# Gated sum by an accumulating DMA, rounding constants in bf16, and a reordered pipeline in a gated cross-attention and fp8 layer block

## The edit

`ec` becomes 16 bits wide: VectorE masks the upper 16-bit word of each f32 element and makes the constant in bf16; GpSimd and VectorE add and subtract it in that type. The addition of the gated output to `x1` is issued by GpSimd as an accumulating DMA between two tiles in SBUF; the store and the next user of `gy` wait for one semaphore per place of the group. GpSimd's slots are written out for all tiles. The order of the steps changes in the prologue and in the slot of each engine.

```diff
-        ec = sb("ec", [P, R2, D], I32)
+        ec = sb("ec", [P, R2, D], U16)
-        fin_done = sem("fin_done")
+        summed = [sem(f"summed{r}") for r in range(R4)]
+        def wait_summed(eng, t):
+            if not t.static() or t.number() >= 0:
+                eng.wait_ge(summed[t.place], 16 * (t.group + 1))
+        def upper(ap):
+            return ap.bitcast(U16).rearrange("p (c two) -> p c two", two=2)[:, :, 1]
...
# round_weight; w_add_magic, add_magic and rounded in the same way
-            eng.tensor_tensor(qb[:, w % R2, :], w_rows[:, w, :], ec[:, w % R2, :].bitcast(F32),
+            eng.tensor_tensor(qb[:, w % R2, :], w_rows[:, w, :], ec[:, w % R2, :].bitcast(BF16),
                               ALU.subtract).then_inc(w_q_done, 1)
...
# magic; w_magic in the same way
-                dve.tensor_scalar(ec[:, r, :], xv[:, r, :].bitcast(I32), EXPONENT_BITS, None,
+                dve.tensor_scalar(ec[:, r, :], upper(xv[:, r, :]), EXPONENT_BITS >> 16, None,
                                   ALU.bitwise_and).then_inc(e_done, 1)
                 dve.wait_ge(e_done, count(t))
-                dve.tensor_scalar(ec[:, r, :].bitcast(F32), ec[:, r, :].bitcast(F32), ROUND_MUL, ROUND_MIN,
+                dve.tensor_scalar(ec[:, r, :].bitcast(BF16), ec[:, r, :].bitcast(BF16), ROUND_MUL, ROUND_MIN,
                                   ALU.mult, ALU.max).then_inc(c_done, 1)
...
# gated_sum, GpSimd
                 pool.wait_ge(gy_done, count(t))
-                pool.tensor_tensor(x1[:, t.place, :], x1[:, t.place, :], gy[:, t.place % R2, :],
-                                   ALU.add).then_inc(fin_done, 1)
+                pool.dma_start(x1[:, t.place, :], gy[:, t.place % R2, :], accum_op=ALU.add).then_inc(summed[t.place], 16)
...
# GpSimd's slot, whole
             def slot(k, live):
+                if live(-2):
+                    dequantise(k.plus(-2))
+                if live(0):
+                    rstd_x(k)
                 if live(-1):
+                    rstd_x1(k.plus(-1))
                     add_magic(k.plus(-1))
-                if live(2):
-                    rstd_x(k.plus(2))
-                if live(-1):
-                    dequantise(k.plus(-1))
-                if live(0):
-                    rstd_x1(k)
                 if live(-3):
                     gated_sum(k.plus(-3))
-            slots(pool, slot)
+            fixed_slots(slot, LOOP0)
...
# ScalarE's slot
             def slot(k, live):
+                if live(0):
+                    scores_rows(k)
+                if live(1):
+                    x_cols(k.plus(1))
                 if live(-1):
                     centre(k.plus(-1))
                     squares(k.plus(-1))
...
                 if live(-1):
                     scale_tile(k.plus(-1))
+                if live(-3):
+                    layer_half(k.plus(-3), 0)
                 if live(0):
                     mix_cols(k)
-                if live(1):
-                    scores_rows(k.plus(1))
                 if live(-3):
-                    layer_half(k.plus(-3), 0)
                     layer_half(k.plus(-3), 1)
                     gated(k.plus(-3))
-                if live(2):
-                    x_cols(k.plus(2))
...
# TensorE's slot, whole
             def slot(k, live):
-                if live(2):
-                    turn_x(k.plus(2))
+                if live(0):
+                    turn_choice(k)
+                if live(1):
+                    scores(k.plus(1))
                 if live(0):
                     mix_sets(k)
                 if live(-2):
                     layer(k.plus(-2), 0, 0)
+                    layer(k.plus(-2), 0, 1)
+                    layer(k.plus(-2), 0, 2)
                 if live(1):
                     turn_scores(k.plus(1))
                 if live(-2):
-                    layer(k.plus(-2), 0, 1)
-                    layer(k.plus(-2), 0, 2)
-                if live(2):
-                    scores(k.plus(2))
-                if live(-2):
                     layer(k.plus(-2), 1, 0)
                     layer(k.plus(-2), 1, 1)
-                if live(1):
-                    turn_choice(k.plus(1))
+                if live(3):
+                    turn_x(k.plus(3))
                 if live(-2):
                     layer(k.plus(-2), 1, 2)
...
# VectorE's slot, whole
             def slot(k, live):
-                if live(-2):
-                    softmax(k.plus(-2))
-                if live(-3):
-                    magic(k.plus(-3))
                 if live(-2):
                     add_sets(k.plus(-2))
                 if live(-3):
                     rounded(k.plus(-3))
+                if live(-2):
+                    variance(k.plus(-2))
+                    tile_maxima(k.plus(-2))
                 if live(-1):
                     top_two(k.plus(-1))
                 if live(-2):
-                    variance(k.plus(-2))
-                if live(1):
-                    x_stats(k.plus(1))
-                if live(-2):
-                    tile_maxima(k.plus(-2))
                     tile_scales(k.plus(-2))
                 if live(-1):
                     choice(k.plus(-1))
                 if live(-3):
                     low(k.plus(-3))
+                if live(-2):
+                    magic(k.plus(-2))
+                if live(1):
+                    x_stats(k.plus(1))
+                if live(-1):
+                    softmax(k.plus(-1))
```

More of the change, by code:

```diff
@@ L29 @@
 I32 = mybir.dt.int32
+U16 = mybir.dt.uint16
 U32 = mybir.dt.uint32
@@ L419, in store @@
                 else:
-                    sp.wait_ge(fin_done, count(t))
+                    sp.wait_ge(summed[t.place], 16 * (t.group + 1))
                     sp.dma_start(out[t.place, bass.ds(row_of(t), P), :],
                                  x1[:, t.place, :]).then_inc(out_stored[t.place], 16)
+            turn_w_high(0)
             turn_w_low(0)
-            turn_w_high(0)
+            turn_w_high(1)
+            turn_w_high(2)
+            reload(first(0))
             turn_w_low(1)
-            turn_w_high(1)
             turn_w_low(2)
-            turn_w_high(2)
             turn_w_high(3)
             turn_w_low(3)
-            reload(first(0))
             turn_w_high(4)
+            reload(first(1))
             turn_w_low(4)
             turn_w_high(5)
-            reload(first(1))
             turn_w_low(5)
+            turn_w_low(6)
             turn_w_high(6)
-            turn_w_low(6)
             turn_w_low(7)
@@ L446, in _ @@
             turn_high(first(1))
+            reload(first(2))
             turn_low(first(1))
-            reload(first(2))
+            store(first(0))
             turn_high(first(2))
-            store(first(0))
             reload(first(3))
@@ L455, in slot @@
                     turn_low(k.plus(-2))
+                if live(-1):
+                    turn_high(k.plus(-1))
                 if live(0):
                     reload(k)
-                if live(-1):
-                    turn_high(k.plus(-1))
                 if live(-3):
@@ L474, in w_add_magic @@
                 pool.wait_ge(w_c_done, w + 1)
-                pool.tensor_tensor(w_rows[:, w, :], w_rows[:, w, :], ec[:, w % R2, :].bitcast(F32),
+                pool.tensor_tensor(w_rows[:, w, :], w_rows[:, w, :], ec[:, w % R2, :].bitcast(BF16),
                                    ALU.add).then_inc(w_t_done, 1)
@@ L526, in add_magic @@
                 pool.wait_ge(c_done, count(t))
-                pool.tensor_tensor(xv[:, r, :], xv[:, r, :], ec[:, r, :].bitcast(F32), ALU.add).then_inc(t_done, 1)
+                pool.tensor_tensor(xv[:, r, :], xv[:, r, :], ec[:, r, :].bitcast(BF16), ALU.add).then_inc(t_done, 1)
             def dequantise(t):
@@ L556, in _ @@
             w_add_magic(0)
+            w_rounded(0)
             w_add_magic(1)
-            w_rounded(0)
+            w_add_magic(2)
             w_rounded(1)
             w_dequantise(0)
-            w_add_magic(2)
             w_rounded(2)
@@ L565, in _ @@
             w_dequantise(2)
+            rstd_x(first(1))
             w_rounded(3)
             w_add_magic(4)
-            rstd_x(first(1))
+            rstd_x(first(2))
+            w_add_magic(5)
             w_rounded(4)
-            w_add_magic(5)
-            rstd_x(first(2))
             w_add_magic(6)
-            rstd_x1(first(0))
             w_dequantise(4)
-            w_add_magic(7)
             w_rounded(6)
             w_dequantise(6)
-            rstd_x1(first(1))
+            rstd_x1(first(0))
+            w_add_magic(7)
             w_rounded(7)
@@ L582, in _ @@
             rstd_x(first(3))
+            rstd_x1(first(1))
             add_magic(first(1))
             dequantise(first(1))
-            rstd_x(first(4))
             rstd_x1(first(2))
-            rstd_x(first(5))
             add_magic(first(2))
-            dequantise(first(2))
-            rstd_x1(first(3))
             gated_sum(first(0))
```

(142 more changed lines are left out.)

## What the kernel has to compute

```python
x = x + tanh(g_xattn) * xattn(layernorm(x), ctx, router, W_q, b_q, itok)
x = x + tanh(g_ffn) * ffn(layernorm(x), weight)

def xattn(tokens, sets, router, W_q, b_q, token_to_sets):
    q = tokens @ W_q.T + b_q
    scores = (q @ router.T) / sqrt(D)            # 64 sets
    scores = where(set is one of the token's 4 candidates, scores, -inf)
    keep the two largest, softmax over them, weighted sum of those two sets

def ffn(x, weight):
    xd = per token and block of 128: fp8_e4m3(x * 448 / amax) * amax / 448
    wd = per block of 128 x 128:     fp8_e4m3(w * 448 / amax) * amax / 448
    return (xd @ wd.T).astype(bfloat16)
```

## Where the time went without the edit

| | |
|---|---|
| median of 3 runs | 533.62 us (532.29 to 533.71) |
| profiled execution: time, span | 532.08 us, 530.3 us |
| TensorE (PE) busy | 472.1 us, 89% |
| VectorE (DVE) busy | 413.4 us, 78% |
| ScalarE (ACT) busy | 346.0 us, 65% |
| GpSimd (POOL) busy | 302.4 us, 57% |
| chain that ended last | PE 74%, DVE 10%, POOL 8%, issue 3%, ACT 2%, DMA 2% |

### Its profile

How to read it: one execution, slowest core, us unless ns; L and a number is a source line. 1 busy time by engine, 2 the same in 40 slices (tenths; PEclk the granted TensorE clock), 3 DMA queues, 4 the chain that set the end, 5 groups by cost and what they waited for, 6 DMA issues and landing times.

```text
span 530.3 us, 8367 instructions
## 1 busy us (share of the span) xinstructions
PE 472.1 (89%) x2580; PEld 238.0 (45%) x2580; DVE 413.4 (78%) x930; ACT 346.0 (65%) x718; POOL 302.4 (57%) x196
## 2 busy tenths in 40 slices
PE   1855431999999999999999999999999999999986
PEld 1253311444555544555555545555544455544333
DVE  3699989788878778877887778788888778788731
ACT  1575973667777776677666677666666766666641
POOL 6577985455555555555555555555555555555541
PEclk9965755799999999999999999999999999999999
DMA  8962456435435444444334444444443344323332
GB/s 294 409 190 46 93 110 124 66 85 164 120 109 118 119 119 119 119 119 116 104 104 112 117 119 119 119 119 119 119 117 111 111 116 119 81 66 88 84 88 91
DMA packets 97782, 64.47 MB, mean 122 GB/s; under 512 B 86812, under 2 KB 86820, under 8 KB 97764
## 3 DMA queue, kind: packets, MB, share of 16 engines
q1 hardware_dynamic: 96624, 63.98, 44.3%
q10 hardware_dynamic: 1140, 0.28, 0.3%
HBM read 26.50 MB, written 16.78 MB: 82 GB/s over the span
## 4 chain that ended last, share of the span: by engine, by line
PE 74%; DVE 10%; POOL 8%; issue 3%; ACT 2%; DMA 2%; DVEq 0%; ACTq 0%; POOLq 0%
PE psF L955 56%; PE psM L937 6%; PE psG L908 5%; PE psX L897 4%; POOL w_rows L475 2%; DVE amax L1208 2%; DVE lo L1103 1%; POOL xv L527 1%; POOL qb L341 1%; DMA r_rows<-in_L_xattn_desc_router 1%; ACT xv L614 1%; POOL xv L533 1%; DVE ec L1223 1%; POOL w_rows L485 1%; DVE qb L1236 1%
## 5 line engine op out<-in xcount | busy, mean ns | idle before, releaser
L955 PE MATMUL psF<-wt,late 128*128 128x512 f16 x1536 | 348.1, 380 | 2.0 <-ACT ob L699 1.9
L955 PEld LDWEIGHTS psF<-wt,late 128*128 128x128 f16 x1536 | 145.9, 98 | 189.7 <-issue 29.3
L527 POOL TENSOR_TENSOR xv<-xv,ec 128x1024 f32<-128x1024 f32 x32 | 75.4, 2356 | 142.9 <-DVE ec L1226 142.9
L614 ACT ACTIVATE xv<-xv,up 128x128 f32<-128x128 f32 x256 | 78.2, 388 | 61.8 <-DVE up L1214 61.8
L533 POOL TENSOR_TENSOR xv<-qb,down 128x1024 f32<-128x1024 bf16 x32 | 61.6, 1925 | 51.9 <-DVE qb L1236 51.9
L1182 DVE SCALAR_TENSOR_TENSOR late<-psM,prob,xs 128x1024 f32<-128x1024 f32 x32 | 41.1, 1284 | 50.1 <-PE psM L937 50.0
L540 POOL TENSOR_TENSOR late<-late 128x1024 f32<-128x1024 f32 x31 | 73.0, 2354 | 3.8 <-ACT late L709 3.8
L693 ACT ACTIVATE hi<-xv 128x1024 f16<-128x1024 f32 x32 | 33.8, 1057 | 37.9 <-POOL xv L533 37.9
L699 ACT ACTIVATE ob<-psF,pow 128x512 bf16<-128x512 f32 x64 | 43.1, 680 | 20.6 <-PE psF L955 20.6
L672 ACT ACTIVATE xv<-late,negm 128x1024 f32<-128x1024 f32 x32 | 36.8, 1149 | 26.1 <-DVE negm L1187 26.1
L897 PE MATMUL psX<-ident,xs 128*128 128x128 f32 x256 | 36.9, 292 | 10.8 <-DMA xs<-in_x 9.4
(11 more groups left out here) (94 smaller groups left out, 477.7 us busy)
## 6 DMA issues: line engine op xcount, KB each, us to landing
xs<-in_x SPq DMA_DIRECT2D x32, 512.0 KB, 3.3
out_x<-late SPq DMA_DIRECT2D x31, 512.0 KB, 2.8
w_rows<-in_L_ffn_weight SPq DMA_DIRECT2D x8, 512.0 KB, 11.8
late<-in_L_xattn_W_q SPq DMA_DIRECT2D x4, 1024.0 KB, 13.1
sets<-in_ctx SPq DMA_DIRECT2D x2, 512.0 KB, 18.0
late<-hi SPq DMA_TRANSPOSE x32, 3.1
late<-lo SPq DMA_TRANSPOSE x32, 3.1
out_x<-late SPq DMA_DIRECT2D x2, 256.0 KB, 2.0
```

Source lines behind the costliest of these rows:

```text
L527: pool.tensor_tensor(xv[:, r, :], xv[:, r, :], ec[:, r, :].bitcast(F32), ALU.add).then_inc(t_done, 1)
L614: ins = act.activation(dst[:, fs], src[:, fs], ACT.Copy, scale=cols[:, f:f + 1])
L955: mm = pe.matmul(psF[h][:], rows[:, r, k, :], wt[:, w, k, h * HALF:(h + 1) * HALF], start=(part == 0 and k == 0), stop=(part == 2 and k == ...
```

## On the chip

The kernel now needs 1.2% less time.

The kernel after the change takes 526.61 us (median of 4 runs, 526.12 to 527.22) against 533.5 us before. The ratio is 0.988, with a 95% interval of 0.9861 to 0.99, so it is 6.9 us less.

The account below looks back on a forecast made before the run. TensorE was taken to set the pace between 148 and 484 us, so only the start could move: 533.6 - 3.7 us from bf16 constants, all else zero, gave 530.0 us, range 521.0 to 538.0.

Parts of the forecast that it names:

- Step 1: TensorE's slots in the steady stretch: the change leaves its work per tile as it is, so no gain was counted.
- Step 2: GpSimd's gated sum, 2.35 us per tile: off the path, removal buys nothing; only the store wants the transfer's result.
- Step 3: Chain before the first layer matmul: bf16 constants cut GpSimd's additions and subtractions by 20%, saving 3.7 us.
- Step 4: Prologue, before the first layer matmul: the new order of steps counted as zero, with a wide spread.
- The named way to the other side: TensorE's slot: ScalarE's late copy costs about 0.5 us in each of 28 slots, about 544 us; slower had chance 0.25.

## Afterwards

### Why the forecast had the direction, and where its steps failed

The forecast was 530 us, by a start 3.7 us earlier and nothing else. Measured was 526.6 us against 533.5 us before. The direction held, in part by luck: in the traces the earlier start ended in no earlier steady stretch, and what they show of the gain comes from the slots and the end, which were counted as zero.

**The main cause.** The new order shortens TensorE's slot, the accumulating DMA is what lets the engines keep that order, and the bf16 constants win back a start that the new prologue had made later. The traces give 2.6 us to 25 slots that go from 13.75 to 13.64 us, 2.2 us to the end, where a wait of 1.9 us of TensorE ahead of the last layers is gone and one of 0.4 us has come, and nothing in sum to the start. The order without the DMA and without bf16 constants took 558.0 us; with the DMA and f32 constants 530.6 us; with both 526.6 us. The old order with both took 531.5 us. So neither the order alone nor the parts alone make the gain. In the old order the DMA and the constants were not run one without the other.

**Step 1: TensorE's work per tile stays as it is, so a slot stays as it is. Wrong.** The matmuls are the same, but their neighbours are not, and a TensorE that is busy for all of a 48 us stretch, as it is before and after, does not show it. A run of 512-column matmuls over the whole array is 0.10 to 0.11 us longer if it follows the scores (128 x 64 tiles) or the mixing of the sets (64 x 128 tiles) than if it follows a matmul over the whole array: 1.83 against 1.73 us for 8, 3.56 against 3.45 us for 16. Before, both stood alone between layer matmuls; after, they stand together, and the price is paid once per slot. With one run of 8 layer matmuls put between the two again, the slot went back to 13.75 us. With the bf16 constants and the DMA in the old order, where VectorE and GpSimd do as little as after the change, it stayed at 13.75 us, so less work beside TensorE is not the cause. And with the scores put next to the mixing in the kernel before, under nearly its full load of VectorE and GpSimd, only one run in a slot was long. The Trainium skill, "TensorEngine Tiling (Array Packing)", section Key Properties, says that changing the tiling mode drains TensorE; the longer runs after tiles of another shape agree with it, by 0.1 us for each return to the whole array here. The mixing itself takes 1.06 us behind the scores as behind a matmul over the whole array.

**Step 2: the gated sum is off the path, so taking it from GpSimd buys nothing, and the transfer's result is wanted only by the store, with tiles of slack. The first half is true of the slots in the old order and wrong for the new; the second is wrong.** GpSimd does its steps in the order in which they are written, and the new order has the sum between the addition of the constant and the multiplication, which lie on a loop through GpSimd, VectorE and ScalarE. With the 2.35 us sum in it and f32 constants this loop took 14.30 us a tile and set the pace, 558.0 us in all. With the sum issued as a DMA, which holds GpSimd for 0.9 us, TensorE set the pace again at 13.64 us, also with f32 constants. What a step costs was judged in the schedule of before, while the change moved the schedule as well. As to the slack, `gy` is wanted again by ScalarE, and VectorE refills the buffer of `x1` when the store has landed, four tiles later: with the DMA and the bf16 constants in the old order VectorE waited twice for such a store at the end, 7.6 us in all, TensorE waited 3.2 us for the last layers' input, and the end took 0.8 us longer than before.

**Step 3: the start is 3.7 us earlier by the bf16 constants. Right in kind, too large, and then given back.** GpSimd's addition fell by 0.22 us in the steady stretch (2.356 to 2.133 us), half of the 0.46 us taken over from another instruction. In the prologue, which the sum is about, and in the old order its additions fell by 0.35 us (2.816 to 2.469 us) and its subtractions by 0.23 us (2.386 to 2.158 us), 12% and 10% instead of 20%; on 11.4 and 7.1 us of the chain that makes 2.1 us, by estimate. On the other side VectorE's pair of passes, counted as zero, fell by 0.27 us (0.694 to 0.427 us in the second; the masking pass kept its 0.694 us). In the old order the DMA and the constants together brought the first layer matmul from 98.3 to 95.8 us, 2.5 us, and the first mixing of the slots forward by 2.9 us. The Trainium skill, "VectorE: DVE Perf Modes", section The perf-mode tier table, has a tensor-scalar operation at 4x for bf16 and 2x for fp32; the trace agrees in kind, with a ratio of 1.6 between the two for these 1024 elements.

**Step 4: the new prologue is worth zero. Wrong in the traces, by 1.8 us.** With f32 constants and the DMA the new order reached the first mixing of its slots at 124.98 us, the kernel before the same stage of work at 123.16 us. About 1.0 us of it is a later first layer matmul (99.33 against 98.30 us) and 1.0 us a slower run of the first 40 (10.17 against 9.19 us); the pieces behind them, up to the mixing, are 0.2 us shorter. In the changed kernel TensorE stood for 12.2 us before the first layer matmul, waiting for the high part's transpose, and the granted clock was 0.50 in the first 4.00 us behind that wait. They hold nine layer matmuls, 0.44 us each, as at 1.2 GHz, where later ones take 0.22 us at 2.4 GHz; the first 40 took 11.04 us. In the kernel before, the granted clock was 0.50 too when TensorE started again after a wait, but there 4.8 us of small matmuls stood ahead of the layer, and over its first 40 matmuls the granted clock was 0.95. So of the 2.7 us by which bf16 constants bring the first layer matmul forward (99.33 to 96.60 us) 1.9 us are left at the first mixing, and the two kernels are level at 123.1 us: an earlier start did not end as an earlier steady stretch.

**The named way to the other side** was a late copy by ScalarE between the turning of the choice and the mixing of the sets, 0.5 us in each slot. After the change TensorE waited for that copy once, for 0.4 us. The new order with f32 constants and GpSimd's sum did show the like, as waits of about 0.6 us for the copy in each slot, but there the 14.30 us loop through GpSimd set the pace.

**Open.** The traces account for 4.9 of the 6.9 us. The rest is between executions without a trace. The wait at the end is gone with f32 constants too, so it belongs to the new order with the DMA; which moved step removes it was not tried.

### What to carry to other kernels

When an engine is busy all the time, compare the same run of instructions behind different neighbours: where a return from another tile shape costs time, as the 0.1 us here, putting the odd shapes next to each other can shorten a full engine without removing work. And when a change moves an operation off an in-order queue and reorders the queues as well, price it in the new order: follow the loop from one tile to the next through all engines, and ask what stands between two of its steps.

### What the hardware showed that was not expected

- Layer matmuls after matmuls over half the array took 0.10 to 0.11 us more per run, at a granted clock of 1.00.
- VectorE masked every other 16-bit word of 1024 in 0.694 us, as long as 1024 whole 32-bit words.
- GpSimd's addition with one operand in bf16 took 2.133 us against 2.356 us, while a multiplication of a bf16 operand by a repeated scale took 1.886 us.
- The accumulating DMA of 512 KB within SBUF landed after 4.5 us and came with a DMA share of 0.66 against 0.43 in a steady stretch; the low part's transposes landed after 4.8 us instead of 3.1 us, with no wait of TensorE for them in the steady stretch.
